# The layer with the maximum takes 56 steps in one turn of its loops instead of 8

**Profile.** How to read it: one execution, slowest core, us unless ns; L and a number is a source line. 1 busy time by engine, 2 the same in 40 slices (tenths; PEclk the granted TensorE clock), 3 DMA queues, 4 the chain that set the end, 5 groups by cost and what they waited for, 6 DMA issues and landing times. The chain is left out here.

```text
span 4213.2 us, 90188 instructions
## 1 busy us (share of the span) xinstructions
PE 3094.3 (73%) x18561; PEld 1986.2 (47%) x18561; DVE 3333.9 (79%) x12831; ACT 2072.6 (49%) x4963; POOL 2596.0 (62%) x2895
## 2 busy tenths in 40 slices
PE   0243347776666676666667649999999999999998
PEld 0111135555555555555555525555555555555554
DVE  8744448888888888888888758888888888888888
ACT  0000036666666666666666625555555555544544
POOL 0266646666666666666666546666666666666664
PEclk9966669999999999999999969999999999999999
DMA  1000036655555555555555446666666666666665
GB/s 46 1 1 1 1 53 112 110 101 104 102 100 103 108 105 103 101 102 105 102 109 105 107 103 171 169 170 170 169 170 169 170 169 170 169 169 169 171 168 132
DMA packets 513515, 490.40 MB, mean 116 GB/s; under 512 B 218529, under 2 KB 487329, under 8 KB 513153
## 3 DMA queue, kind: packets, MB, share of 16 engines
q1 hardware_dynamic: 454976, 385.28, 34.2%
q0 software_dynamic: 58304, 102.98, 17.8%
HBM read 331.19 MB, written 156.77 MB: 116 GB/s over the span
## 5 line engine op out<-in xcount | busy, mean ns | idle before, releaser
L2524 POOL DMA_INDIRECT s_rows<-h_dram,s_idx x1044 | 991.7, 950 | 535.6 <-DVE s_idx L2731 278.6
L2117 POOL TENSOR_SCALAR m_h<-m_xg,m_rs,m_nm 128x128 f32<-128x128 f32 x522 | 394.7, 761 | 560.1 <-DVE m_nm L2314 560.1
L2634 PE MATMUL sp_g<-s_wb,s_hT 128*128 128x512 f16 x2349 | 608.6, 379 | 0.0
L2647 PE MATMUL sp_g<-s_proj,s_onehot 128*128 128x384 f16 x3132 | 594.1, 326 | 0.0
L2108 POOL DMA_INDIRECT m_xg<-in_x_dram,m_idx x522 | 507.2, 972 | 130.6 <-issue 118.3
L2624 PE MATMUL sp_p<-s_lhs,s_dT 128*128 128x384 f32 x1044 | 463.8, 526 | 96.5 <-DVE s_proj L2759 95.8
L2555 ACT ACTIVATE s_proj<-sp_p,s_share 128x384 f16<-128x384 f32 (+1 forms) x522 | 298.0, 571 | 380.5 <-PE sp_p L2624 380.5
L2647 PEld LDWEIGHTS sp_g<-s_proj,s_onehot 128*128 128x128 f16 x3132 | 306.4, 98 | 231.2 <-issue 58.4
L2145 ACT ACTIVATE m_h<-m_x,m_nm,m_rs 128x128 f32<-128x128 f32 x783 | 328.2, 486 | 172.6 <-DVE m_nm L2314 170.5
L709 POOL DMA_INDIRECT lists_src<-p_ent,p_pos x256 | 249.4, 974 | 254.8 <-issue 222.8
L2759 DVE SCALAR_TENSOR_TENSOR s_proj<-sp_p,s_share,s_proj 128x384 f16<-128x384 f32 (+1 forms) x522 | 320.0, 613 | 76.2 <-ACT s_proj L2555 76.2
(11 more groups left out here) (261 smaller groups left out, 7705.2 us busy)
## 6 DMA issues: line engine op xcount, KB each, us to landing
m_x<-in_x_dram SPq DMA_DIRECT2D x261, 192.0 KB
h_dram<-m_h1s SPq DMA_DIRECT2D x261, 192.0 KB
q_dram<-m_q_rows SPq DMA_DIRECT2D x261, 192.0 KB
s_h_rows<-h_dram SPq DMA_DIRECT2D x261, 192.0 KB
s_q_rows<-q_dram SPq DMA_DIRECT2D x261, 192.0 KB
out_dram<-s_out_rows SPq DMA_DIRECT2D x261, 192.0 KB
s_erow<-lists_dst SPq DMA_DIRECT2D x261, 128.0 KB
s_erow<-lists_src SPq DMA_DIRECT2D x261, 128.0 KB
```

What stands on the lines that cost most here:

```text
L2117: G_.tensor_scalar(h[:, st.slot(2), 3 + q, :], xg[:, st.slot(4), q, :], rs[:, st.slot(4), 3 + q:4 + q], nm[:, st.slot(4), 3 + q:4 + q], AL ...
L2524: G_.indirect_dma_start(out=rows[:, s4, q, :], out_offset=None, in_=h1_dram[0:G * GROUP, :], in_offset=bass.IndirectOffsetOnAxis(ap=idx[:, ...
L2634: T.matmul(bank[:, t, :], hT[:, st.slot(4), of, t * P:(t + 1) * P], wb[:, w, :], start=(q == 0), stop=False, skip_group_check=True)
L2647: mm = T.matmul(ps_g[s2][:, t, 0:H3], onehot[:, st.slot(4), k, t * P:(t + 1) * P], proj[:, s2, k, w, :], start=False, stop=(k == 1 and w = ...
```

**Timings so far.**

| what | us |
|---|---|
| median of 3 runs | 4211.08 (4210.74 to 4213.97) |
| the profiled execution, by its own time | 4215.18 |
| its span in the trace | 4213.2 |
| first to last `add_x` of the layer with the maximum | 600.3 to 2410.3 |

**Task.**

```
edge_index = jnp.stack([src, dst])
h = jnp.maximum(_layernorm(x, axis=-1), 0.0)
x = x + _L0_gnn_ref(h, edge_index, W1, b1, W2, b2)     # layer with the maximum
h = jnp.maximum(_layernorm(x, axis=-1), 0.0)
x = x + _L1_gnn_ref(h, src, dst, ...)                  # gated layer with two means
...
feat = jnp.concatenate([x_col, x[row] - x_col], axis=-1)
messages = jax.nn.relu(feat @ W1 + b1) @ W2 + b2
out = jax.ops.segment_max(messages, col, num_segments=x.shape[0])
```

**Modification.** The loop of the layer with the maximum gets a body of 7 * UN = 56 steps on all five engines. `Step` takes the body's length as an argument in place of UN, and `fixed_loop` takes it as `span`; the 24 straight steps ahead stay. Now G = 261 makes 24 straight steps, (261 - 24) // 56 = 4 turns of 56, and 13 steps plus the lags' tail, so each engine branches back 3 times. The stages, their lags, buffers and semaphores are the same, and the gated layer keeps its body of 8. (In the new program all lines from L92 on stand one lower, and those of the layer two lower: `add_x` is L2338.)

```diff
     def t(self):
-        return self.i * UN + self.c
+        return self.i * self.span + self.c
...
-def fixed_loop(eng, total, stages):
-    turns = (total - PEEL * UN) // UN
-    rest = total - (PEEL + turns) * UN
+def fixed_loop(eng, total, stages, span=UN):
+    turns = (total - PEEL * UN) // span
+    rest = total - PEEL * UN - turns * span
...
-    with eng.Fori(0, turns) as i:
-        for n in range(PEEL * UN, (PEEL + 1) * UN):
-            for lag, stage in stages:
-                stage(Step(i, n - lag))
+    if turns > 0:
+        with eng.Fori(0, turns) as i:
+            for n in range(PEEL * UN, PEEL * UN + span):
+                for lag, stage in stages:
+                    stage(Step(i, n - lag, span))
...
+    SPAN = 7 * UN
...
-                fixed_loop(pool, G, [(6, gather), (8, normalize), (13, carried)])
+                fixed_loop(pool, G, [(6, gather), (8, normalize), (13, carried)], SPAN)
```

More of the change, by code:

```diff
@@ L38, with __init__ @@
 class Step:
-    def __init__(self, i, c):
-        self.i, self.c = i, c
+    def __init__(self, i, c, span=UN):
+        self.i, self.c, self.span = i, c, span
         self.peeled = isinstance(i, int)
@@ L56, in count @@
     def count(self, per=1, back=0):
-        return (self.i * UN + (self.c - back + 1)) * per
+        return (self.i * self.span + (self.c - back + 1)) * per
     def landed(self, turns, back=0, per=16):
-        return (self.i * (UN // turns) + ((self.c - back) // turns + 1)) * per
+        return (self.i * (self.span // turns) + ((self.c - back) // turns + 1)) * per
 def loop(eng, turns, stages):
@@ L89, in fixed_loop @@
             if n >= lag:
-                stage(Step(0, n - lag))
-    with eng.Fori(0, turns) as i:
-        for n in range(PEEL * UN, (PEEL + 1) * UN):
-            for lag, stage in stages:
-                stage(Step(i, n - lag))
+                stage(Step(0, n - lag, span))
+    if turns > 0:
[3 more added lines that the diff above has]
+                    stage(Step(i, n - lag, span))
     for n in range(rest + max(lag for lag, _ in stages)):
@@ L97, in fixed_loop @@
             if n - lag < rest:
-                stage(Step(turns, PEEL * UN + n - lag))
+                stage(Step(turns, PEEL * UN + n - lag, span))
 def build(nc, n_nodes, n_edges, x, src, dst, weights, out):
@@ L2081, in rows_out @@
                         sp.dma_start(group_rows(dram, st), tile[:, st.slot(4), :]).then_inc(sems[st.slot(2)], 16)
-                fixed_loop(sp, G, [(0, edges_in), (6, x_in), (5, list_out), (14, rows_out)])
+                fixed_loop(sp, G, [(0, edges_in), (6, x_in), (5, list_out), (14, rows_out)], SPAN)
                 for sems in (d_q, d_h1, d_lst):
@@ L2184, in _ @@
                 fixed_loop(act, G, [(11, gains_turned), (8, deviation), (4, sorted_edges), (13, normalize1), (9, columns), (8, normalize),
-                                    (12, deviation1), (9, hidden)])
+                                    (12, deviation1), (9, hidden)], SPAN)
         @block.tensor
@@ L2245, in results @@
                     mm.then_inc(S["xp"], 1)
-                fixed_loop(pe, G, [(10, messages), (9, turn_rows), (11, results), (3, sort), (9, mlp), (10, turn_gains)])
+                fixed_loop(pe, G, [(10, messages), (9, turn_rows), (11, results), (3, sort), (9, mlp), (10, turn_gains)], SPAN)
         @block.vector
@@ L2362, in _ @@
                 fixed_loop(v, G, [(12, add_x), (10, run_maximum), (10, gains), (12, statistics1), (8, scales), (8, shifts), (12, averages1),
-                                  (5, row_numbers), (10, one_hot), (2, edge_slots), (12, scales1), (12, shifts1), (7, statistics), (7, averages)])
+                                  (5, row_numbers), (10, one_hot), (2, edge_slots), (12, scales1), (12, shifts1), (7, statistics), (7, averages)], SPAN)
 def layer_gru_sparse(nc, env):
```

**Estimate beforehand.** DVE, stalled at each branch while its code is read again, was taken to bound the stage. 4215.2 - 162.5 + 3 = 4055.7 us in the profiled execution, 4.1 us above the median, gave 4052 us, range 4037 to 4090.

**Effect.** The kernel now needs 3.9% less time.

The changed kernel takes 4045.21 us (median of 4 runs, 4042.88 to 4050.68) against 4210.91 us before (4 runs): ratio 0.9605, 95% interval 0.959 to 0.962. The forecast was 4052 us, range 4037 to 4090. The profiled execution took 4046.36 us, 168.8 us less than the one shown of before.

A forecast was written before the change was run, and what follows sets the result against it.

The forecast's parts named there:

- What DVE waits for: Layer with the maximum: idle time ahead of `add_x`, 152.6 us in 28 places, is DVE reading its own code again.
- 25 branches at 6.5 us: 25 of 28 branches removed save 162.5 us; each 6.5 us includes 5.45 ahead of `add_x` and 0.88 at L2343.
- Three branches at 7.5 us: Three kept branches cost 6.5 us each plus 1 us for the other four engines, 3 us more in all.
- 6.30 us a step: Straight steps inside the 56 keep the loop's pace of 6.30 us; bounds 6.25 and 6.35.
- Nothing outside the stage: The change touches only the layer with the maximum; the gated layer stays as long as now.
- (a): All five engines fetch at the three branches, stalls adding up: at most 72 us, time 4063 to 4124; chance 10%.
- the order of arrival: At a turn's end DVE reaches its branch last, so equal stalls on the other engines end before DVE's.
- (b): The stall comes every 8 steps with the buffers' rounds, not the branch, so it stays: 4211 us; chance 3%.
- (c): Gated layer's loop is moved in memory and stalls at 28 branches, 6.5 us each: 182 us, 4234 us; chance 3%.
- (d): Code fetches come late in mid-body: 112 on DVE, 99 us (4151) at 0.88 us or 610 us (4662); chance 3%.

The follow-up runs named there:

- 28 and 60 increments: Kernel before with 28 or 60 semaphore increments on DVE ahead of the loop of the layer with the maximum: 4232.35 us (ratio 1.0073) and 4212.91 us (1.0019).
- 16 and 24: Kernel before with 16 or 24 semaphore increments on DVE ahead of the loop of the layer with the maximum: 4031.26 us (ratio 0.9586) and 4037.05 us (0.9608).
- the run with 16 steps there: Changed kernel with 16 steps in place of 8 in a turn of DVE's gated-layer loop: 4114.65 us, ratio to the kernel before 0.9795.

**Why the prediction was right.**

- **What DVE waits for.** Right: idle time "issue" at the branch was the reading of the engine's own code; where DVE alone differs and its body has 8 steps, packets and waits go together: 121 or 122 packets of q14 from 800 to 2200 us with the 28 long waits (before, 28 and 60 increments), 6 with waits of 0.3 us (16 and 24). Straight code is read too, 69 packets with 232 steps in one turn, but ahead of its use. The prediction put it down to a body heavier than the gated layer's. The runs with 16 to 28 increments show that its place counts as much: 370 instructions fit if they reach over three pieces.
- **25 branches at 6.5 us.** Right in sum: the stage became 161.8 us shorter, 159.5 were forecast. The split of the 6.5 us was wrong: the 0.88 us at L2343 do not come off by themselves, since PE at half clock is as late (60 increments).
- **Three branches at 7.5 us.** Too much: DVE's waits are (9.5 + 7.0) / 3 = 5.5 us each, and the nine steps over the three branches took 72.7 us, 16 us more than nine of 6.30: 5.3 us a branch, 6.5 us less in all than the sum had. The first wait became shorter, where 1 us more was allowed for the four other engines; the second became longer.
- **6.30 us a step.** Too low. Of the 224 steps from 717.6 to 2150.7 us, the 215 that do not lie over a branch took 6.33 us each (6.35 in the first 67 steps, the upper bound). That is 6 us in all and takes back what the branches gave; that the sum of the stage came out within 3 us is partly luck, two sizes that were off the opposite way. The excess sits in 28 steps of 6.5 to 6.8 us, most of them at the same places of each turn; the others took 6.28. Small waits "issue" (3.0 us in 9 places at L2352 and less elsewhere, 6 us in all) are part of it; the rest stays open. DVE with 232 steps in one turn keeps 6.30, so it is not the price of straight code as such.
- **Nothing outside the stage.** 3.3 us ahead of it and 3.6 us behind it were not in the sum; both traces show the same work there, and one execution each does not tell them from chance.
- **The rivals.** (a) did not come: three branches cost 16 us together, so the stalls stand side by side, as the order of arrival had it. (b) is out: with 16 increments the buffers come round every 8 steps as before, and the waits are gone. (c) did not come; the run with 16 steps there puts its price at 5 to 6 us a branch, somewhat under the 6.5. (d) is there in small: 6 us of short waits, not 99.

The Trainium skill's rule ("Runtime: NRT & Kernel Launch", section "Instruction fetch mechanics") holds in kind: a branch to code that is gone waits for a fetch, 5.45 us here. Its sizes are pieces of 256 instructions and 512 kept. Four pieces of 128 make the same 512. But an estimate with its pieces of 256, the first holding the same 10 instructions of the body before, has the body in two pieces with 16, 24, 28 and 60 increments alike; the runs part between 24 and 28, where pieces of 128 put it, and the measurement decides.

**What to carry to other kernels.**

Idle time that no semaphore ends, at the first instruction of a loop's body, once a turn, was here the engine reading its own code: look at the instruction queue's packets per turn. Before unrolling, find out how many pieces the body reaches over; a few harmless instructions ahead of the loop can give as much as seven times the code, and a longer body in a loop that fits can lose half of what this one gained (1.9 of 3.95%). A wait that is removed is worth its time only if the next engine is ready, and one that stood idle may come back at half clock, as PE did here after 5.66 us (granted clock 0.53).

**What was not expected of the hardware.**

The cost of a loop's branch goes in a step, not gradually: a wait of 0.3 us ahead of `add_x` with the body in three pieces of 128 instructions, 5.8 us in four (24 against 28 increments, 4037 against 4232 us). And the wait for a fetch is shorter where the other engines stand at a branch of their own: 3.2 us against 5.3 us with the long body, 3.2 against 5.0 us with the short one.
